# A transformer layer on 8 cores: more of the down weights stored as bf16 ahead, the second pass' forms built four steps later, a third input buffer in the prologue

**Trace summary.** How to read it: one execution, slowest core, us unless ns; L and a number is a source line. 1 busy time by engine, 2 the same in 40 slices (tenths; PEclk the granted TensorE clock), 3 DMA queues, 4 the chain that set the end, 5 groups by cost and what they waited for, 6 DMA issues and landing times.

```text
span 3353.9 us, 51737 instructions; the slowest of 8 cores (3318.8 to 3353.9 us)
## 1 busy us (share of the span) xinstructions
PE 3136.0 (94%) x19494; PEld 1858.3 (55%) x19494; DVE 1832.2 (55%) x2954; ACT 747.7 (22%) x1527; POOL 403.0 (12%) x762
## 2 busy tenths in 40 slices
PE   4899999999989999999999999999999978889993
PEld 2444444444434444444444444468888867778881
DVE  6433333332536643145444444467777787677887
ACT  5200000003536210023222222211211211112223
POOL 0111111111100101011111111111111111111110
PEclk8899999999999899999999999999999999999995
DMA  6899999999697567867676777779988878999985
GB/s 202 122 133 134 133 134 134 133 134 145 91 184 271 122 108 118 149 117 139 119 136 118 141 132 137 144 213 180 188 187 188 220 226 189 185 203 213 234 260 213
DMA packets 157728, 547.52 MB, mean 163 GB/s; under 512 B 18465, under 2 KB 46913, under 8 KB 150082
## 3 DMA queue, kind: packets, MB, share of 16 engines
q0 software_dynamic: 102208, 404.90, 68.1%
q1 hardware_dynamic: 47210, 127.01, 11.7%
q10 hardware_dynamic: 8064, 12.30, 1.8%
HBM read 786.44 MB, written 110.12 MB: 267 GB/s over the span
## 4 chain that ended last, share of the span: by engine, by line
PE 81%; DMA 12%; DVE 3%; issue 2%; ACT 1%; DVEq 0%; SPq 0%; ACTq 0%; POOL 0%; POOLq 0%
PE ps L734 28%; PE ps L972 21%; PE ps L832 20%; PE ps L899 3%; PE ps L943 2%; DMA out<-pool 2%; DMA pool<-usp 2%; PE ps L666 2%; DMA pool<-downw 2%; DMA moesp<-pool 1%; DMA pool<-projw 1%; DMA pool<-downbf 1%; DMA pool<-hupsp 1%; PE ps L723 1%; ACT pool L1031 1%
## 5 line engine op out<-in xcount | busy, mean ns | idle before, releaser
L972 PE MATMUL ps<-pool 128*128 128x256 bf16 x8960 | 1003.5, 275 | 75.6 <-DVE pool L1581 75.4
L972 PEld LDWEIGHTS ps<-pool 128*128 128x128 bf16 x8960 | 882.7, 99 | 196.4 <-issue 85.6
L734 PE MATMUL ps<-pool 128*128 128x512 bf16 x4368 | 943.7, 379 | 0.9 <-DVE pool L1455 0.8
L734 PEld LDWEIGHTS ps<-pool 128*128 128x128 bf16 x4368 | 427.2, 98 | 516.4 <-issue 2.3
L832 PE MATMUL ps<-pool 128*128 128x512 bf16 x3072 | 666.0, 380 | 1.0 <-ACT pool L1031 1.0
L832 PEld LDWEIGHTS ps<-pool 128*128 128x128 bf16 x3072 | 301.2, 98 | 365.5 <-issue 5.0
L1578 DVE TENSOR_TENSOR pool<-pool 128x1024 bf16<-128x1024 bf16 x320 | 220.5, 689 | 225.8 <-PE ps L972 110.0
L1290 DVE TENSOR_TENSOR pool<-pool 128x2048 bf16<-128x2048 bf16 x48 | 58.8, 1225 | 379.7 <-DMA pool<-wconv 379.7
L1581 DVE TENSOR_TENSOR pool<-pool 128x1024 bf16<-128x1024 bf16 x320 | 218.8, 684 | 0.1
L1142 ACT ACTIVATE pool<-ps 128x512 f32<-128x512 f32 x156 | 93.1, 597 | 544.1 <-PE ps L734 543.3
L635 POOL DMA_DIRECT2D pool<-downbf x200 | 105.6, 528 | 580.3 <-PE ps L972 536.8
(11 more groups left out here) (213 smaller groups left out, 2465.7 us busy)
## 6 DMA issues: line engine op xcount, KB each, us to landing
pool<-downbf POOLq DMA_DIRECT2D x200, 512.0 KB, 7.7
pool<-wconv POOLq DMA_DIRECT2D x144, 512.0 KB, 8.0
pool<-upw POOLq DMA_DIRECT2D x128, 512.0 KB, 8.2
pool<-downw POOLq DMA_DIRECT2D x120, 512.0 KB, 9.2
downbf<-downw POOLq DMA_DIRECT2D x100, 512.0 KB, 11.5
pool<-xpad SPq DMA_DIRECT2D x16, 2048.0 KB, 10.7
pool<-fc1w POOLq DMA_DIRECT2D x32, 512.0 KB, 9.8
x2sp<-pool SPq DMA_DIRECT2D x8, 2048.0 KB, 14.9
```

The source lines that it names most:

```text
L734: it = te.matmul(pbf[pair_bank(j, i)], w[:, k * 128 : (k + 1) * 128], x[:, k * 512 : (k + 1) * 512], start=(k == 0), stop=(k == 15))
L972: it = te.matmul(pbf[down_bank(f, i)][:, p * 256 : (p + 1) * 256], dfm7[:, 2 * gr + a, fi, p * 128 : (p + 1) * 128], b[:, a, bi], start=(g ...
```

**Starting point.**

- time, median of 3 runs: 3349.78 us (3348.63 to 3352.35)
- profiled execution: its time, span of the slowest core: 3355.02 us, 3353.9 us
- spans of the 8 cores: 3318.8, 3346.2, 3327.6, 3351.5, 3330.6, 3353.9, 3324.2, 3347.7 us
- TensorE busy: 3136.0 us, 94% of the span
- VectorE, ScalarE, GpSimd busy: 55%, 22%, 12%
- TensorE idle in down, for VectorE's sums: 75.4 us
- TensorE idle in the prologue, for VectorE's normalizing: 55.6 us
- HBM read, written: 786.44 MB, 110.12 MB
- issue to landing, median: 2 MB of input; f32 granule of down; bf16 granule; conversion in HBM: 10.7; 9.2; 7.7; 11.5 us

**Reference program.**

```python
# x: (2, 4096, 4096) f32
x = x + layernorm(attn(layernorm(x)))
#   attn: a conv of width 3 (4096 -> 3*1024) gives q, k, v; projections wq, wk, wv; causal softmax
#   attention in blocks of 128 rows, 16 heads of 64; wo; proj_w (1024 -> 4096)
x = x + layernorm(ffn(layernorm(x)))
# ffn:
h = relu(x @ up_w) ** 2                        # 4096 -> 8192
shared = h @ down_w                            # 8192 -> 4096
latent = (x @ fc1_w) @ expert_w * sum(top2(x @ gate_w))   # 4096 -> 2048 -> 2048
return shared + latent @ fc2_w                 # 2048 -> 4096
```

**Modification.** Before, 100 of down's 160 granules were converted ahead. Now 124 are converted before down begins (each of f = 1 to 6 has 14 of its 20, where f = 1 to 3 had 8 and f = 4 to 6 had 12; f = 0 and 7 have all, as before), and 12 more, gr 7 and 17 of f = 1 to 6, are copied during the first pass and used in the second alone. The additional copies before down are issued in fc1 (two per four granules in place of one) and in up. The forms of the second pass are built from step 12 of f = 7 to step 11 of f = 8, in place of 8 and 7. The prologue gets a third input buffer, two sets of statistics, the statistics of the next tile ahead of the normalizing of this one, and ScalarE computes the next tile's scale after the first of its four copies, in place of the third.

```diff
--- before.py
+++ after.py
@@ -39,7 +39,8 @@
 
 R_FORMS = (3840, 36608, 118528, 151296)
 R_CFM = 69376
-RA_XIN = (69376, 85760)
+RA_XIN = (69376, 85760, 196352)
+XBUF = (0, 1, 2, 0, 1, 2, 0, 1, 0)
 RA_T1S = (102144, 110336)
 R_CONVSL = 184064
 N_CONVSL = 6
@@ -116,7 +117,8 @@
 E_UP = 48
 E_DOWN = 176
 E_END = E_DOWN + 16 * NGR
-CVT = tuple((f, gr) for f in range(FB) for gr in range(NGR) if f in (0, 7) or gr % 5 in (1, 3) or (f >= 4 and gr % 5 == 0))
+CVT_PRE = tuple((f, gr) for f in range(FB) for gr in range(NGR) if f in (0, 7) or gr % 5 in (0, 1, 3) or gr % 10 == 2)
+CVT = CVT_PRE + tuple((f, gr) for f in range(1, 7) for gr in (7, 17))
 FC1_HEAD = ((0, 0), (1, 0), (0, 1), (1, 1))
 GF = 7
 GU = 32
...
@@ -288,8 +290,8 @@
     nc.const_aps.register(F32, EPS, eps_col)
 
     s_bn = stats[:, 0:48].rearrange("p (a b) -> p a b", a=8)
-    s_mv = stats[:, 48:50]
-    s_r = stats[:, 50:51]
+    s_mv = [stats[:, 48:50], stats[:, 52:54]]
+    s_r = [stats[:, 50:51], stats[:, 54:55]]
     negm = [stats[:, 16 + 8 * i : 24 + 8 * i] for i in range(2)]
     lsum = [stats[:, 32 + 8 * i : 40 + 8 * i] for i in range(2)]
     linv = [stats[:, 48 + 8 * i : 56 + 8 * i] for i in range(2)]
@@ -432,11 +434,11 @@
 
     def sp_program(sy):
         for t in range(NTILE):
-            if t >= 2:
-                sy.wait_ge(sem["an"], t - 1)
+            if t >= 3:
+                sy.wait_ge(sem["an"], t - 2 if t < 8 else 7)
             r0 = 2 * TP * t
             rows = 128 if t < NTILE - 1 else T + 4 - r0
-            sy.dma_start(xin[t % 2][0:rows], dxp[r0 : r0 + rows]).then_inc(sem[f"ax{t % 2}"], 16)
+            sy.dma_start(xin[XBUF[t]][0:rows], dxp[r0 : r0 + rows]).then_inc(sem[f"ax{XBUF[t]}"], 16)
         sy.wait_ge(sem["cp"], 4 * NPH)
         sy.dma_start(bv_row, dbv).then_inc(sem["bvl"], 16)
 
@@ -558,9 +560,10 @@
         for n in range(3 * NPH):
             p, i = n // 3, n % 3
             if n == 0:
+                po.wait_ge(sem["ax1"], 48)
+            if n == 3:
+                po.wait_ge(sem["an"], 6)
                 po.wait_ge(sem["ax0"], 64)
-            if n == 3:
-                po.wait_ge(sem["ax0"], 80)
             if n >= N_CONVSL:
                 q = p - 2
                 po.wait_ge(sem["cp"], 4 * q + (1, 3, 4)[i])
@@ -623,16 +626,21 @@
             po.dma_start(dst, src).then_inc(ws[slot_of(g)], 16)
             if E_EXP <= g < E_UP and g % 2 == 1:
                 convert(1)
-            if E_PAIR <= g < E_EXP and g % 4 == 3:
+            if E_PAIR <= g < E_EXP and g % 2 == 1:
                 convert(1)
-            if g >= E_UP and (g % 4 == 3 or g % 12 == 5):
+            if g >= E_UP and (g % 4 == 3 or (g % 4 == 1 and g < E_UP + 112)):
                 convert(1)
-        po.wait_ge(sem["cvt"], 16 * len(CVT))
+        po.wait_ge(sem["cvt"], 16 * len(CVT_PRE))
         for g in range(E_DOWN, E_END):
             slot_free(po, PREV[g])
             f, gr = (g - E_DOWN) // NGR, (g - E_DOWN) % NGR
-            src = dcvt[CVT.index((f % FB, gr))] if (f % FB, gr) in CVT else ddown[f % FB, gr]
+            if f == FB and gr == 0:
+                po.wait_ge(sem["cvt"], 16 * len(CVT))
+            ready = CVT_PRE if f < FB else CVT
+            src = dcvt[CVT.index((f % FB, gr))] if (f % FB, gr) in ready else ddown[f % FB, gr]
             po.dma_start(wslot[slot_of(g)], src).then_inc(ws[slot_of(g)], 16)
+            if 1 <= f < 7 and gr in (5, 15):
+                convert(1)
 
 
     def conv_bank(m, q):
@@ -1013,9 +1021,12 @@
         def rstd(t):
 
             se.wait_ge(sem["av"], t + 1)
-            se.activation(s_r, s_mv[:, 1:2], AF.Ln, bias=EPS, scale=1.0).then_inc(sem["ach"], 1)
+            r = s_r[t % 2]
+            if t >= 2:
+                se.wait_ge(sem["an"], t - 1)
+            se.activation(r, s_mv[t % 2][:, 1:2], AF.Ln, bias=EPS, scale=1.0).then_inc(sem["ach"], 1)
             se.wait_ge(sem["ach"], ach.up())
-            se.activation(s_r, s_r, AF.Exp, bias=0.0, scale=-0.5).then_inc(sem["ar"], 1)
+            se.activation(r, r, AF.Exp, bias=0.0, scale=-0.5).then_inc(sem["ar"], 1)
 
         rstd(0)
         for t in range(NTILE):
@@ -1030,7 +1041,7 @@
                 for dst, f in ((forms12, 0), (forms34, 2)):
                     se.activation(dst[:, :, g * 8 : g * 8 + 8, p0 : p0 + c1], src[:, f : f + 2, :, 0:c1],
                                   AF.Identity).then_inc(sem["atc"], 1)
-                if g == 2 and t + 1 < NTILE:
+                if g == 0 and t + 1 < NTILE:
                     rstd(t + 1)
         se.wait_ge(sem["cst"], 144)
         for m in range(W3C):
@@ -1268,18 +1279,29 @@
         ve.memset(eps_col, EPS).then_inc(sem["cstv"], 1)
         ve.memset(ones_f32, 1.0).then_inc(sem["ones"], 1)
         ve.memset(ones2, 1.0).then_inc(sem["ones"], 1)
-        for t in range(NTILE):
-            par = t % 2
-            ve.wait_ge(sem[f"ax{par}"], 16 * (t // 2 + 1))
+        def input_stats(t):
+
+            b = XBUF[t]
+            ve.wait_ge(sem[f"ax{b}"], 16 * (1 + XBUF[0:t].count(b)))
+            if t >= 1:
+                ve.wait_ge(sem["av"], t)
+            if t >= 2:
+                ve.wait_ge(sem["an"], t - 1)
             for i in range(8):
-                it = ve.bn_stats(s_bn[:, i], xin[par][:, i * 512 : (i + 1) * 512])
+                it = ve.bn_stats(s_bn[:, i], xin[b][:, i * 512 : (i + 1) * 512])
             it.then_inc(sem["vch"], 1)
             ve.wait_ge(sem["vch"], vch.up())
-            ve.bn_aggr(s_mv, s_bn).then_inc(sem["av"], 1)
+            ve.bn_aggr(s_mv[t % 2], s_bn).then_inc(sem["av"], 1)
+
+        input_stats(0)
+        for t in range(NTILE):
+            if t + 1 < NTILE:
+                input_stats(t + 1)
             ve.wait_ge(sem["ar"], t + 1)
             if t >= 2:
                 ve.wait_ge(sem["atr"], 4 * (t - 1))
-            ve.tensor_scalar(t1s[par], xin[par], s_mv[:, 0:1], s_r, ALU.subtract, ALU.mult).then_inc(sem["an"], 1)
+            ve.tensor_scalar(t1s[t % 2], xin[XBUF[t]], s_mv[t % 2][:, 0:1], s_r[t % 2], ALU.subtract,
+                             ALU.mult).then_inc(sem["an"], 1)
 
         def conv_weights(p):
 
@@ -1733,8 +1755,8 @@
                 else:
                     ve.wait_ge(fl[3], 32)
                 build_forms(0, q)
-            if (f == 7 and gr >= 8) or (f == 8 and gr < 8):
-                q = gr - 8 if f == 7 else 12 + gr
+            if (f == 7 and gr >= 12) or (f == 8 and gr < 12):
+                q = gr - 12 if f == 7 else 8 + gr
                 if q < 16:
                     ve.wait_ge(fl[(q // 2) % 4], 16 * (2 + q // 8 + (1 if (q // 2) % 4 == 3 else 0)))
                 else:
```

**After the run.** Change in run time: -1.7%.

| | before | after |
|---|---|---|
| time, median of 3 runs | 3349.78 us | 3295.36 us (3292.12 to 3303.58) |
| ratio, 95% interval | | 0.9831 (0.9817 to 0.9846) |
| profiled execution, its slowest core | 3355.02 us, core 5 | 3303.58 us, core 7 |
| TensorE idle in down for VectorE's sums, slowest core | 75.4 us | 27.7 us |
| conv begins, mean of the 8 cores | 110.9 us | 106.2 us |

The time lies 4 us from the 3291 us of the prediction and inside its range. The profiled execution is the longest of the three; which core is the slowest changes from run to run. Executions in which the cores of a die ran at a lower granted clock are left out of every time and ratio of this document: one in each experiment, and three of the eight of the kernel before beside them.

A forecast was written before the change was run, and what follows sets the result against it. It took VectorE's chain with ScalarE and input to bound the prologue, and VectorE's load waits to hold TensorE in down. Gains of 17 + 12 + 30 = 59 us gave 3291 us, range 3268 to 3318.

The forecast's parts named there:

- the prologue: Prologue before conv: tiles follow every 8.7 us instead of 10.57, and 2 us of tile 7's wait goes; 17 us gained.
- the two terms of down: In down: 12 us at the change of pass and 30 us in the second pass.
- The second pass: Down's second pass: f32 granules fall from 60 to 24, so 39 of VectorE's 65.7 us wait go; TensorE gains 30.
- The change of pass: Between down's passes: building forms four steps later hides the moesp load, 9 us, plus 3 us of lighter work; 12 us.
- sums that meet lighter other work: At the change of pass: 3 us gained where the sums meet lighter other work, beside 9 us of waiting gone.
- The added conversions: Before down: 24 more conversions in stages where TensorE is always busy at DMA share 0.72; counted as nothing.
- The forecast's way to a slower kernel: Before down: 24 conversions each delay queued weights by half an 11.5 us landing; 138 us, ending at 3429 us; slower: chance 0.02.

**Why the prediction was right, and which of its terms were wrong.**

The forecast of 3291 us stands beside 3295.36 us measured, a gain of 54 us where 59 were forecast. That the sum came so near is luck: the prologue gave 12 us less than its term, the two terms of down 14 us more. (A stretch f is 20 granules of down; f = 0 to 7 are the first pass, f = 8 to 15 the second. Its times are means of the eight cores in the profiled executions.)

**The main cause of the gain is that more of down's granules are loaded as bf16: with the conversions of the kernel before put back, and all else as changed, the kernel took 0.9947 of the time before in place of 0.9831, which is 39 of the 57 us that 1 - 0.9831 of 3349.78 us makes.** The uncertainty of the 39 is some 8 us, and by the mean span of the eight cores it is 30 of 55. The six stretches f = 9 to 14, where those granules are loaded, take 418.3 us before, 377.4 after, and 419.1 with the old conversions. With the old builds put back instead, the ratio was 0.9870, 13 us with an uncertainty of 9; the 5 us left for the prologue agree with the 4.7 us by which conv begins earlier, as far as such a remainder can.

**The second pass was forecast at 30 us and gave 41: the wait was sized about right, and what the matmuls lose behind a wait had no term.** The prediction scaled VectorE's 65.7 us of waiting for f32 granules by their number, 24 instead of 60, and let TensorE see 30 of the 39 us. TensorE's idle time in f = 9 to 14 fell from 38.1 to 6.7 us, by 31. Two errors met in that figure: the 65.7 us are the slowest core's, where the mean was 55.4, and of these 47 us went (8.7 were left), more than four fifths, where the scaling let three fifths go.

So the wait isn't so much per f32 granule. In f = 10 to 14 there were 48 f32 granules before, 30 in the changed kernel without the twelve copies of the first pass, and 20 in the changed kernel; these five stretches took 347.2, 314.4 and 306.7 us, and five without a wait take 5 x 61.1 = 305.5. (f = 9 is left out of this, since VectorE works out the norm's coefficients in it and TensorE stood 4.53 us for them in the changed kernel too.) The wait is what is left when a granule lands later than the ring can cover, and here it had gone while 20 f32 granules remained. The bf16 granules show it: they are as large as before, but stand in the same queue, and landed in 8.9 us in place of 14.1.

The f32 count alone doesn't make the wait either: the first pass had the same 60 and TensorE did not wait, with landings of 7.8 us (f32) and 6.2 us (bf16) between 2340 and 2640 us before. What the second pass adds there is the first half's output: loads and stores of SyncE, 18% of the engines' time between 2866 and 3060 us before, beside which the granules landed in 15.8 and 14.3 us. Nor does SyncE's queue alone: in the changed kernel it had 22% in the same window, and the granules landed in 9.6 and 8.9 us. The Trainium skill says in "DMA: Bandwidth & Descriptors", section "Queues, rings and completion order", that each DMA engine takes turns between the queues that have work for it. The trace agrees with that in part: before, the granules landed twice as late beside SyncE's queue; in the changed kernel the f32 ones took 9.6 us in the first pass too, without it. Taking SyncE's traffic away was not tried, so its part in the wait is argued and not shown.

The other 9.5 of the 41 us are matmuls that ran faster. Idle time apart, TensorE took 380.2 us for f = 9 to 14 before and 370.7 after, at a mean granted clock of 0.970 and 0.994; time and clock multiply to 369 and 368 us, so the clock accounts for the difference. Behind 4.39 us without a matmul the granted clock stood at 0.5, its lower level of 1.2 GHz, and the next granule took 4.88 us in place of 3.22.

**The change of pass was forecast at 12 us and measured 15 (f = 7 and 8: 146.6 to 131.6 us).** The step was right: with the builds four steps later VectorE waits for moesp at most 1.0 us, where it cost 3.3 to 13.0 us on the eight cores. TensorE's idle time fell by 8.7 us, where 9 were forecast; the other 6.4 us are for the most part the clock again (0.961 to 1.000, some 5 of 130.6 us), where the forecast had 3 us for sums that meet lighter other work. With only the builds put back the stretch cost 9 us, so that some 6 of the 15 are owed to the conversions, or to both together; why the old builds cost less beside the new conversions stays open.

**The prologue was the step that failed: 17 us forecast, 4.7 measured.** The prediction took a closer pace for eight tiles, and all of it as gain, because conv starts behind them. The pace was right: from tile 0 to tile 7 the statistics start every 8.3 us ((70.90 - 12.60)/7), where 8.7 were taken. What it left out is the last tile. Its load waits for the first buffer, until tile 6 is normalized at 78.5 us, and VectorE has it 9.7 us later. VectorE stands for it 8.3 to 10.7 us on the eight cores, and now with tile 7's normalizing still to do, because the next tile's statistics come first. Before, the normalizing of tile 7 started at 93.8 us on the slowest core; after, at 93.55. With tile 8 in the third buffer its load was issued one tile earlier, by 8.7 us in the mean of the cores; the wait was 0.54 us and conv began 9.8 us earlier: that puts the prologue's gain at 14.5 us, near the 17 forecast. The prediction had such a wait in its rows, 3.08 us before tile 7, for a load into a buffer that had just come free, and read it as a cost that the third buffer ends. It did end there (0.42 us), and came back larger one tile later, where the third buffer wasn't used.

**The added conversions cost little, where the forecast had nothing.** From conv's begin to down the cores took 2086.1 us before and 2087.7 after. With the old conversions and all else as changed it was 2080.6, and in the four runs with the new ones 2083.2 to 2087.7: 3 to 7 us, in a stretch where the kernel before and the run with its conversions differ by 5.5. Single cores differ more: in the profiled execution cores 2 and 7 took 13 and 14 us longer there than before, core 3 took 8 us less. The twelve copies of the first pass had no term in the sum; f = 1 to 6 took 372.4 and 375.8 us on two cores with them, where 366.8 is the time without a wait, and at most 367.7 on the other six. The forecast's way to a slower kernel, 138 us of queueing, didn't come.

**What to carry to other kernels.**

A wait for a queue need not be shared out evenly among its entries: here, once loads landed within what the ring covers, nearly the whole wait was gone with two fifths of the slow loads still there; so read landings in the stretch that waits, not over the span. Count what a stall costs behind it too: of the 41 and 15 us gained in down, 9.5 and some 5 were clock and not wait. When work is pulled ahead in an in-order engine, look at the last round: a short last load in the wrong buffer can give back most of what the earlier rounds gained. A load that a change of pass needs can be hidden by moving its reader, if the steps between have nothing else to wait for.

**What the runs showed of the hardware.**

A load of 36 rows (0.59 MB) on SyncE's queue took as long as one of 128 rows (2 MB). Issued at 78.6 us, its 36 packets started from 82.0 to 85.2 us and took 1.1 us each in the mean beside the conv weights (0.8 us in the prologue before), and VectorE had it at 88.3: 9.7 us, against a median of 9.8 us for the 2 MB loads. By the fit in "DMA: Bandwidth & Descriptors" of the Trainium skill, section "Anatomy of one DMA" (2.0 us and the bytes at 436 GB/s, for the GpSimd queue with nothing else said to run), an estimate would be 3.4 us; the measurement decides. 3.4 us of it passed before the first packet and some 2 us behind the last. In the trace 12 writes of 4 bytes follow its packets, where 16 follow the 128 of a full tile: three packets to each in place of eight, so fewer rows did not shorten the load in proportion. Issued just ahead of the conv weights in place of 7 us behind them, with the third buffer, the same load took 8.3 us in the mean of the cores in place of 9.2; so standing behind them cost it about 1 us, and conv gained by the load's earlier issue. What the conv weights' running beside it cost was not tried.

A DMA share doesn't say how well a queue does: in windows of the second pass it stood at 0.94 with TensorE idle 37.5 of 410 us, and at 0.95 with no idle time in 200 us, while the bytes moved rose from 221 to 243 GB/s.
